# Moving the parts stores behind the second max rows, and the side work of the last group behind the half products

## The edit

Two things. SyncE stores the second batch's four parts after the second max rows of group 0, where it had stored them before group 0's stack load; the wait for them to be in DRAM stands ahead of the load of group 4, the first that reads them (before, ahead of group 2's). The loop of SyncE over the groups is unrolled for this. And in the last group the side work of a half step is done in one run behind that half's `weigh`, where it had stood one place behind each score tile; so two score tiles stand next to each other. A few places of TensorE and ScalarE are renumbered.

```diff
--- before.py
+++ after.py
@@ -347,32 +347,34 @@
             sp.wait_ge(pool_rows_set, 2 * BUF - 1)
             load_stack(1, 1)
 
-            sp.wait_ge(high_set, FIRST + 2)
-            for which in (1, 0):
-                store_part(1, which, 0)
-            for i, which in enumerate((1, 0)):
-                sp.wait_ge(pool_low_set, i + 1)
-                store_part(1, which, 1)
-
-            sp.wait_ge(parts_stored[1], 6 * 16)
+            def store_second_batch():
+
+                sp.wait_ge(high_set, FIRST + 2)
+                for which in (1, 0):
+                    store_part(1, which, 0)
+                for i, which in enumerate((1, 0)):
+                    sp.wait_ge(pool_low_set, i + 1)
+                    store_part(1, which, 1)
 
             def group(n, j, load=True, last=False):
                 if load:
 
+                    if n + 2 == GPB:
+                        sp.wait_ge(parts_stored[1], 6 * 16)
+
                     sp.wait_ge(ring_filled, 1 + FILLS * n)
                     load_stack(n + 2, (j + 2) % BUF)
 
                 sp.wait_ge(ring_drained, turn_rank(n, 1) + 1)
                 store_max_rows(1, j % BUF)
+                if n == 0:
+                    store_second_batch()
                 if not last:
                     sp.wait_ge(ring_drained, turn_rank(n, 0) + 1)
                     store_max_rows(0, (j + 1) % BUF)
 
-            with sp.Fori(0, (NG - 2) // BUF) as k:
-                for j in range(BUF):
-                    group(k * BUF + j, j)
-            group(NG - 2, (NG - 2) % BUF, load=False)
-            group(NG - 1, (NG - 1) % BUF, load=False, last=True)
+            for n in range(NG):
+                group(n, n % BUF, load=n + 2 < NG, last=n == NG - 1)
 
             for p in range(len(PIECES)):
 
@@ -525,12 +527,12 @@
                     mix_out(1, place - 34)
                 elif place == 37:
                     turn_h(2)
-                elif place == 41:
+                elif place == 42:
                     mix_k(2)
-                elif place in (42, 43):
-                    mix_r(2, place - 42)
-                elif place in (46, 47):
-                    mix_out(2, place - 46)
+                elif place in (43, 44):
+                    mix_r(2, place - 43)
+                elif place in (47, 48):
+                    mix_out(2, place - 47)
 
                 elif place in (51, 52):
                     turn_attention(12 + place - 51, range(GPB - 1))
@@ -572,8 +574,6 @@
                             if e is not None:
                                 max_half(e, buf, half)
                             score_tile(n, u, j, first, last)
-                            if last and s >= FREE:
-                                beside_last_group((s - FREE) * (GH + 1) + u % GH)
                         if part == 1 and s == 1:
                             pe.wait_ge(v_staged, n + 1)
                         if part == 1 and s % HS == 1 and not (first and s == 1):
@@ -584,8 +584,9 @@
                             weigh(n, behind, j, 1 - part, last)
                         elif not first:
                             weigh(n - 1, STEPS + behind, j - 1, 1 - part)
-                    if last and s >= FREE:
-                        beside_last_group((s - FREE) * (GH + 1) + GH)
+                        if last and s >= FREE:
+                            for place in ((0, 1), (2, 3, 4))[part]:
+                                beside_last_group((s - FREE) * (GH + 1) + place)
 
 
             pe.wait_ge(dve_rows_set, 1)
@@ -711,7 +712,7 @@
 
             def before_exponential(place):
 
-                if place == 13:
+                if place == 16:
                     copy_h(0)
                 elif place == 20:
                     take_gate(0)
@@ -719,9 +720,9 @@
                     copy_h(1)
                 elif place == 32:
                     take_gate(1)
-                elif place == 38:
+                elif place == 40:
                     copy_h(2)
-                elif place == 45:
+                elif place == 46:
                     take_gate(2)
 
             def group(n, j, first=False, last=False):
```

## What the kernel has to compute

```python
q = x * rotation; k = x * entangle; v = x          # per head, 8 channels
scores = einsum('bhid,bhjd->bhij', q, k) / sqrt(8)
attn = einsum('bhij,bhjd->bhid', softmax(scores), v)
h = layernorm(x + attn)
h_prev = h shifted by one token (zero first)
xr = mu_r * h + (1 - mu_r) * h_prev
xk = mu_k * h + (1 - mu_k) * h_prev
r = sigmoid(xr @ W_r.T); k2 = square(relu(xk @ W_k.T))
out = layernorm(h + r * (k2 @ W_v.T))
```

## The kernel as it stood

| what | value |
|---|---|
| time, median of 3 | 440.17 us (438.9 to 441.08) |
| the profiled execution's own time | 441.52 us |
| its span | 439.7 us |
| TensorE matmul busy | 391.3 us (89%) |
| VectorE busy | 357.3 us (81%) |
| ScalarE busy | 307.4 us (70%) |
| TensorE's one wait for `q_stack<-max_turned`, at step 8 of group 0 | 16.0 us, ended at 81.60 us |
| DMA issues of SyncE for the stack of group 1 | from 40.62 us |
| DMA issues of SyncE for the stores of the second batch's parts | 46.26 to 52.36 us |
| the second batch's parts landed | 62.80 us |

### One profiled run, no edit

How to read it: one execution, slowest core, us unless ns; L and a number is a source line. 1 busy time by engine, 2 the same in 40 slices (tenths; PEclk the granted TensorE clock), 3 DMA queues, 4 the chain that set the end, 5 groups by cost and what they waited for, 6 DMA issues and landing times.

```text
span 439.7 us, 9188 instructions
## 1 busy us (share of the span) xinstructions
PE 391.3 (89%) x3133; PEld 159.6 (36%) x3133; DVE 357.3 (81%) x414; ACT 307.4 (70%) x580; POOL 42.7 (10%) x88
## 2 busy tenths in 40 slices
PE   3589990599999999999979999999999999999954
PEld 2243430233333333333323333333333334454423
DVE  4489890399999999999967999999999997845656
ACT  3300780388888888888866888888888886556561
POOL 9510000000000000000000000000000000112221
PEclk9999995699999999999988999999999999999986
DMA  5460712001100200020011000200000000000020
GB/s 125 88 187 25 231 48 68 18 1 49 50 3 3 68 34 1 9 73 22 0 32 69 7 1 20 68 16 1 3 2 3 3 2 1 2 0 1 1 72 24
DMA packets 9795, 15.73 MB, mean 36 GB/s; under 512 B 1496, under 2 KB 6488, under 8 KB 9304
## 3 DMA queue, kind: packets, MB, share of 16 engines
q1 hardware_dynamic: 9272, 14.88, 11.4%
q10 hardware_dynamic: 480, 0.26, 0.3%
HBM read 8.59 MB, written 5.24 MB: 31 GB/s over the span
## 4 chain that ended last, share of the span: by engine, by line
PE 74%; DMA 7%; ACT 5%; DVE 5%; SPq 4%; issue 3%; ACTq 1%; POOL 0%; POOLq 0%; DVEq 0%
PE max_ps L401 32%; PE ring_ps L433 29%; PE ring_ps L419 6%; DMA q_parts<-qk_parts 3%; DVE neg_max L787 2%; DMA q_stack<-max_turned 2%; PE max_ps L454 2%; ACT attn_T L693 2%; ACT probs L741 2%; SPq L305 1%; SPq L309 1%; ACTq L659 1%; PE ring_ps L410 1%; PE max_ps L495 1%; PE max_ps L486 1%
## 5 line engine op out<-in xcount | busy, mean ns | idle before, releaser
L787 DVE TENSOR_REDUCE neg_max<-max_ps 128x1 f32<-128x1024 f32 x256 | 308.7, 1223 | 48.9 <-PE max_ps L401 47.8
L741 ACT ACTIVATE probs<-ring_ps 128x512 f32<-128x512 f32 x512 | 278.2, 597 | 84.9 <-PE ring_ps L419 65.1
L401 PE MATMUL max_ps<-k_stack,q_stack 62*128 62x512 f32 x512 | 196.2, 472 | 27.5 <-DMA q_stack<-max_turned 16.0
L419 PE MATMUL ring_ps<-q_stack,k_stack 64*128 64x512 f32 x512 | 194.5, 456 | 0.1
L433 PE MATMUL ring_ps<-probs,v_aug 128*32 128x256 f32 (+1 forms) x1920 | 162.4, 411 | 3.0 <-ACT attn_T L693 2.7
L401 PEld LDWEIGHTS max_ps<-k_stack,q_stack 62*128 62x128 f32 x512 | 83.0, 200 | 137.4 <-DVE neg_max L787 83.2
L419 PEld LDWEIGHTS ring_ps<-q_stack,k_stack 64*128 64x128 f32 x512 | 80.6, 189 | 17.6 <-ACT probs L741 10.3
L433 PEld LDWEIGHTS ring_ps<-probs,v_aug 128*32 128x32 f32 x1920 | 38.2, 108 | 87.2 <-ACT probs L741 63.7
L1010 POOL TENSOR_TENSOR max_high<-neg_max,no_max 128x16 bf16<-128x16 f32 x16 | 3.5, 220 | 331.5 <-DVE neg_max L787 331.5
L687 ACT ACTIVATE max_turned<-ring_ps 32x128 fp32r<-32x128 f32 x16 | 4.3, 267 | 13.5 <-PE ring_ps L410 13.5
L1049 POOL TENSOR_TENSOR rstd<-var_eps,minus_half 128x4 f32<-128x4 f32 (+1 forms) x10 | 9.0, 899 | 43.8 <-DVE var_eps L844 43.8
(11 more groups left out here) (68 smaller groups left out, 123.2 us busy)
## 6 DMA issues: line engine op xcount, KB each, us to landing
k_stack<-k_parts SPq DMA_DIRECT2D x28, 128.0 KB
q_stack<-q_parts SPq DMA_DIRECT2D x28, 128.0 KB
k_parts<-qk_parts SPq DMA_DIRECT2D x4, 512.0 KB, 4.4
q_parts<-qk_parts SPq DMA_DIRECT2D x8, 256.0 KB, 4.8
x_sb<-in_L_attn_inputs_dram SPq DMA_DIRECT2D x4, 256.0 KB, 3.7
out_dram<-y_sb SPq DMA_DIRECT2D x3, 256.0 KB, 2.3
k_stack<-qk_parts SPq DMA_DIRECT2D x8, 64.0 KB
q_stack<-max_turned SPq DMA_DIRECT2D x32, 8.0 KB
```

The lines of the kernel that those rows point to most:

```text
L401: mm = nc.tensor.matmul(max_ps[:, e % 2, half, :], q_stack[first:first + MAX_ROW, buf, tile // HS2, h % 2, tile % HS2 * P:(tile % HS2 + 1) ...
L419: nc.tensor.matmul(ring_ps[:, slot(fill_rank(0, u, last)), :], k_stack[at:at + ALL_ROWS, j % BUF, h % 2, tile * P:(tile + 1) * P].bitcast( ...
L741: nc.scalar.activation(probs[:, (j + s) % PROBS, SCORE_ORDER[h], :], ring_ps[:, slot(fill_rank(0, u, last)), :], ACT.Exp, scale=SCALE).the ...
L787: nc.vector.tensor_reduce(neg_max[:, tile // (NT // 2), column:column + 1], max_ps[:, e % 2, :, :].rearrange("p k t -> p (k t)"), AX.X, AL ...
```

## On the chip

Run time went down by 2.6%.

The changed kernel takes 427.87 us (median of 4, 427.53 to 430.87) against 439.99 us (438.9 to 441.08): 12.1 us less, a ratio of 0.974 (95% interval 0.969 to 0.979). The profiled execution took 428.18 us by itself, with a span of 426.4 us where the kernel before had 439.7 us.

The account below looks back on a forecast made before the run. The prediction took the kernel to be bound, where the stores move, by one DMA, the second max rows. It summed 440.2 - 6 - 2.5 = 431.7 us and predicted 431.5 us, 8 times in 10 between 423.5 and 436.5.

Parts of the forecast that it names:

- forecast to shrink by 6 us: TensorE's wait for the second max rows in group 0 shrinks from 16 to about 10 us.
- the max rows still stand behind group 2's stack load: SyncE's queue in group 0: max rows, issued at about 61 us, still land behind a load issued from 46.3 us.
- two loads of 17 to 18 us each in series end near 75.4 us: Group 1's load ends at 57.9 us, group 2's 17.5 us later, and the max rows land with it.
- The 6 us: Gain where the stores move, from the shorter TensorE wait for the second max rows; one term of the sum.
- The other side: Slower case: loads share queues, group 1's lands some 8 us late, renumbered places add VectorE waits; about 444 us, slower chance 0.04.
- the max rows could pass the load in the queue: Faster case in group 0: all 16 us of the wait go and the time is near 422 us.
- 2.5 us were forecast: Net gain in the last group, from joined score tiles and side operations, against the later copy of h.
- The term of 14 split pairs of score tiles out of 22: Last group: joining two score tiles saves 0.20 us, some 14 of 22 pairs were split, 2.8 us in all.
- The term for side operations: Last group: side operations that now stand together save perhaps half a microsecond.
- TensorE goes there from one instruction straight to the next: Last group before the change: TensorE runs without gaps between instructions.
- the 1 us forecast: Last group: ScalarE copies the first h after step 8's first exponential, so the first k mix waits about 1 us longer.

## Looking back

### Why the prediction was right, and where its sizes were off

The time was forecast at 431.5 us, between 423.5 and 436.5; it is 427.9 us. The direction held, and so did the place of each gain. Both gains came out larger than forecast, and one loss too. In the last group, terms that were missed on either side partly cancelled.

**The main cause of the measured outcome is that the second max rows of group 0 (the negated row maxima for the second half of its queries) reach SBUF earlier.** TensorE's step 8 of group 0 cannot start without them. Its wait fell from 16.0 to 6.2 us and the step starts 9.0 us earlier in the trace, of a span shorter by 13.3 us. With SyncE's half of the change alone, the kernel took 432.4 us against 440.0 us, 7.5 us less, with a wait of 6.1 us. The other part is the last group: with that half alone the kernel took 436.1 us, 3.9 us less.

**The wait was forecast to shrink by 6 us; the step came 9.0 us earlier.** The reasoning was that the max rows still stand behind group 2's stack load in the DMA queues, and that two loads of 17 to 18 us each in series end near 75.4 us. That the load holds them back is shown: with the max rows issued ahead of that load, the wait went away altogether and the kernel took 419.7 us. The step that was mis-sized is the length of a load behind another one. Group 1's load was awaited until 58.69 us (57.87 us before), and group 2's and the max rows were down by 72.56 us, 13.9 us later and not 17.5 us. The 18.1 us read before the change ran from the first issue into a free queue, and SyncE alone needed until 71.00 us to issue those DMAs; in the changed kernel they were all queued by 52.8 us, while group 1's load was still running. So the likely reading is that a duration counted from the first issue into an empty queue includes the issuing, and that this part vanishes when the transfer queues behind another. A part of group 2's load also moved beside group 1's: from 46 to 54 us the DMA engines were 0.24 to 0.44 busy, against 0.13 later. No run parts the two. And the 9.0 us are by a trace with a long wait: with the last group's half alone, whose stores stand as before, step 8 started at 80.42 us, which would make the gain 7.8 us.

**The 6 us were one term for two things that SyncE's change does.** The wait for the stores moves, and so does the stores' place in the queues, for which the prediction had no term of its own. Each was measured: with the stores left at their old place and only the wait moved, the kernel took 431.2 us and the max rows landed 4.0 us later than in the changed kernel. So the stores' new place behind the max rows is worth 4.0 us of step 8's 9.0 us, and the wait that moved with it 5.0 us.

**The other side was that the early loads or the new places add waits and the kernel gets slower.** The load of group 1 did come later, but by 0.8 us, and TensorE's matmuls waited 1.3 us for it where they had not waited (its weight load waited 1.8 us where it had waited 0.5 us). That the max rows could pass the load in the queue, for 422 us, did not happen. With them issued ahead of the load, which ends the wait in another way, the kernel took 419.7 us, 2 us less than that: after a long wait TensorE runs at a granted clock of 0.50 (72 to 77 us in the changed kernel), which the prediction had no term for.

**In the last group 2.5 us were forecast and 3.35 us came** (3.8 us by the first transpose, whose place in the order moved). The forecast's own terms, 2.8 and 0.5 us less 1 us, make 2.3 us. The term of 14 split pairs of score tiles out of 22, 0.20 us each, fits the trace: counted from start to next start and without waits, the score tiles hold TensorE 17.56 us before and 14.86 us after, with 0.35 us of that lost at the low clock told below. The term for side operations (the transposes and the products of the mix) that now stand together was mis-sized at half a microsecond. Two transposes in a run take 1.02 us (362.58 to 363.60 us), one alone 0.59 us (357.96 to 358.55 us), so a run of two saves 0.16 us. Two products of the mix take 1.09 us in a run and 0.64 us each alone (386.32 to 386.96 us before), which saves 0.19 us. The changed kernel has 13 such neighbours where one stood before, about 2 us. With one piece of side work of each half step moved ahead of the half product, which cuts ten of these joints, the stretch grew by 1.75 us; 0.57 us of that is a half product that now stands ahead of the first k mix, and the other 1.2 us make 0.12 us a joint.

**Two waits in the last group were overlooked.** The forecast said that TensorE goes there from one instruction straight to the next. Before the change it waited three times in that stretch (total, how many, the longest):

```profile
PE max_ps L478 <- DVE qk_parts L875: 1.1, 2, 0.6
PE max_ps L454 <- ACT attn_T L693: 0.4, 1, 0.4
```

Of these, the wait of 0.56 us at 406.89 us and the one of 0.38 us at 389.48 us are gone in the changed kernel, 0.9 us more of gain. The third is the one told next.

**The late copy of h costs more than the 1 us forecast.** ScalarE copies the first h behind an exponential, and the first k mix waits 1.95 us where it waited 0.55 us. TensorE's clock then falls. Windows of the changed kernel (stretch, us, busy of TensorE matmul, weight load, VectorE, ScalarE, GpSimd, granted clock, DMA share and rate):

```profile
370.00:372.00 2.00, 0.19 (x4) 0.00 (x0) 1.36 (x2) 1.06 (x3) 0.00 (x0) 1.00 0.00 0
372.00:375.00 3.00, 2.86 (x13) 1.06 (x14) 2.87 (x11) 1.09 (x2) 1.01 (x1) 0.85 0.00 0
375.00:377.00 2.00, 2.00 (x9) 1.78 (x9) 0.75 (x3) 0.14 (x1) 0.00 (x0) 0.50 0.00 0
```

TensorE did next to nothing for 2 us, and from 375 to 377 us the granted clock is 0.50, which is 1.2 GHz of 2.4 GHz; before the change, with the wait of 0.55 us, it was 1.00 in the like stretch (380 to 388 us). The work of that time, on TensorE's timeline of the changed kernel:

```profile
373.20 0.73 PE L421 MATMUL ring_ps<-q_stack,k_stack 64*128 64x512 f32 x2
...
374.69 2.08 PE L488 MATMUL max_ps<-w_T,qk_parts 128*128 128x128 f32 x8
376.70 1.09 PE L421 MATMUL ring_ps<-q_stack,k_stack 64*128 64x512 f32 x2
377.71 0.64 PE L435 MATMUL ring_ps<-probs,v_aug 128*32 128x256 f32 x8
```

The half step from 373.20 us took 3.50 us where the same work took 2.31 us at full clock (386.46 to 388.77 us), and the next pair 1.01 us instead of 0.65 us: some 1.5 us more, on top of 1.4 us more waiting. The gross gain in the last group is therefore about 6.3 us by the rows (3.35 + 1.4 + 1.5). Pairs and runs explain 4.9 us of it and the two waits that are gone 0.9 us; the last half microsecond stays open, and moving the copy of h was not tried.

### What to carry to other kernels

A small DMA that an engine waits for costs what stands ahead of it in the queues, not its size: 16 KB of max rows took about 2 us after an empty queue and 10 to 15 us behind loads and stores. So issue the small urgent transfer first, and put the big transfers and the waits on them behind it, as far as their first reader allows. When two transfers are to be queued one behind the other, don't price the second by the time that it took from its first issue into a free queue: here that was 17 to 18 us, and 13.9 us behind another. A wait of TensorE can cost more than its length: here 6.2 us of waiting were followed by some 2 us lost at the lower clock. And where an engine runs without gaps, count how often kinds of work alternate: here each change between them cost 0.1 to 0.2 us.

### What the runs showed of the hardware

The last part of a stack load moves on few DMA engines. Windows of the changed kernel, the last two columns the mean share of the 16 DMA engines and GB/s:

```profile
56.00:63.00 7.00, 5.70 (x57) 2.33 (x53) 5.35 (x5) 5.03 (x11) 0.98 (x4) 1.00 0.13 52
63.00:71.00 8.00, 3.41 (x36) 1.07 (x32) 4.08 (x4) 3.37 (x7) 0.00 (x0) 0.96 0.81 254
```

While only stack loads are under way (56 to 63 us: the end of group 1's and then group 2's), the 16 engines are 0.13 busy, which is two of them, and move 52 GB/s. With the stores beside it (63 to 71 us) they move 254 GB/s at a share of 0.81. The load's q part and the max rows both have a slowest dimension of two, the broadcast copies or the two rows. The Trainium skill, DMA: Bandwidth & Descriptors, section Rules for kernel authors, says that the slowest dimension sets over how many engines a DMA is split, and that a leading broadcast of c copies keeps it to at most c engines. The trace agrees: a share of 0.13 is two of 16. Max rows kept to the same two engines would wait for all of the load, and the 10.07 us in the changed kernel fit that; these rows do not show which engines they used. That another shape of the q loads would shorten the wait was not tried.

The clock of TensorE fell after a wait of 1.95 us in the last group, and how long it stayed low differed: in the kernel that issues the second max rows ahead of group 2's load, after the same 1.95 us wait, the stretch from the first transpose of the last group to its last products took 49.66 us where it takes 48.39 us in the changed kernel. Its window of that time (the granted clock is the third number from the end):

```profile
361.00:368.00 7.00, 5.05 (x22) 1.60 (x22) 4.82 (x14) 2.61 (x5) 1.01 (x1) 0.64 0.00 0
```

The granted clock is 0.64 over 361 to 368 us, against 0.86 over 369 to 376 us in the changed kernel, for the same work behind the same wait. Like work from the first transpose of h to the third pair of score tiles behind the first k mix took 12.34 us there and 11.06 us in the changed kernel. The Trainium skill, TensorE: Matmul & The Clock Gate, Part 1, says that the clock has two levels, 1.2 and 2.4 GHz, and follows how busy TensorE has been; the 0.50 and 1.00 of the short windows agree.
